# Reordering the hand-over from linear attention to the feed-forward network

**Profile.** The page is one execution under the profiler, slowest core; times in us unless marked ns, Lnnn a source line. Parts: engine busy times, 40 slices in busy tenths (PEclk is TensorE's granted clock), DMA queues, the critical chain, the costliest instruction groups (busy, mean ns, idle before and its releaser), DMA issues.

```text
span 2809.7 us, 50059 instructions; the slowest of 8 cores (2799.9 to 2809.7 us)
## 1 busy us (share of the span) xinstructions
PE 2743.0 (98%) x17224; PEld 1661.9 (59%) x17224; DVE 2148.3 (76%) x2709; ACT 1899.9 (68%) x3095; POOL 482.0 (17%) x1096
## 2 busy tenths in 40 slices
PE   7999999999889999999999999999999999999998
PEld 4444444444346666666666666666666666666665
DVE  6767777776877877877788777777887787778877
ACT  2223323333568878888888878888888788888886
POOL 1112112110011111122111111221111112211111
PEclk9999999999999999999999999999999999999999
DMA  8559988752635666676566667665666665666654
GB/s 240 153 105 152 162 127 160 138 124 67 215 106 177 192 200 192 182 199 185 176 190 191 204 188 202 177 181 182 187 193 198 194 208 175 180 181 184 186 193 150
DMA packets 326470, 491.53 MB, mean 175 GB/s; under 512 B 208464, under 2 KB 208592, under 8 KB 325712
## 3 DMA queue, kind: packets, MB, share of 16 engines
q1 hardware_dynamic: 315920, 469.47, 58.8%
q0 software_dynamic: 10304, 18.88, 5.5%
HBM read 400.19 MB, written 71.30 MB: 168 GB/s over the span
## 4 chain that ended last, share of the span: by engine, by line
PE 89%; DMA 3%; DVE 3%; issue 1%; SPq 1%; ACT 1%; POOL 0%; DVEq 0%; POOLq 0%; ACTq 0%
PE bk L360 31%; PE bk L378 31%; PE bk L340 8%; PE bk L243 7%; PE bk L264 7%; PE bk L275 5%; DMA xnT<-xn 2%; DVE prod L516 1%; PE bk L292 1%; DVE den L518 1%; SPq L1141 1%; DMA wkf<-wk_n 1%; DMA qscr<-qn 0%; DVE qn L531 0%; PE bk L327 0%
## 5 line engine op out<-in xcount | busy, mean ns | idle before, releaser
L360 PE MATMUL bk<-xnF,w 128*128 128x256 bf16 x8192 | 938.7, 273 | 15.6 <-DMA xnF<-xn 10.9
L378 PE MATMUL bk<-w2r,yb 128*128 128x512 bf16 x4096 | 925.3, 379 | 0.0
L360 PEld LDWEIGHTS bk<-xnF,w 128*128 128x128 bf16 x8192 | 802.2, 98 | 165.2 <-issue 18.5
L899 ACT ACTIVATE kbuf<-bk,b1s 128x256 int32<-128x256 f32 x1024 | 425.7, 471 | 364.0 <-PE bk L360 363.7
L378 PEld LDWEIGHTS bk<-w2r,yb 128*128 128x128 bf16 x4096 | 400.8, 98 | 435.9
L602 DVE TENSOR_TENSOR y1b<-y1b,y0b 128x1024 f32<-128x1024 f32 x256 | 312.6, 1221 | 247.0 <-ACT y1b L918 242.8
L607 DVE TENSOR_TENSOR jbi<-jbi,y1b 128x1024 f32<-128x1024 int32 x256 | 313.6, 1225 | 8.8
L611 DVE SCALAR_TENSOR_TENSOR jbi<-jbi,y0b 128x1024 f32<-128x1024 f32 x256 | 313.1, 1223 | 6.6
L910 ACT ACTIVATE segb<-kbuf,cst 128x1024 int32<-128x1024 int32 x256 | 294.7, 1151 | 7.3
L918 ACT ACTIVATE y1b<-segb,cst 128x1024 f32<-128x1024 int32 x256 | 290.6, 1135 | 0.0
L916 ACT ACTIVATE y0b<-segb 128x1024 f32<-128x1024 int32 x256 | 269.6, 1053 | 4.2
(11 more groups left out here) (104 smaller groups left out, 2338.0 us busy)
## 6 DMA issues: line engine op xcount, KB each, us to landing
w2r<-w2scr SPq DMA_DIRECT2D x512, 512.0 KB, 4.9
xr<-xin SPq DMA_DIRECT2D x128, 512.0 KB, 8.1
yout<-rr SPq DMA_DIRECT2D x64, 512.0 KB, 3.3
qscr<-qn SPq DMA_DIRECT2D x64, 256.0 KB, 6.3
w2scr<-w_d POOLq DMA_DIRECT2D x32, 256.0 KB, 8.9
mscr<-mst SPq DMA_DIRECT2D x32, 256.0 KB, 4.8
msb<-mscr SPq DMA_DIRECT2D x16, 512.0 KB, 11.0
wkf<-wk_n SPq DMA_DIRECT2D x4, 1024.0 KB, 12.8
```

What stands on the lines that cost most here:

```text
L360: ins = pe.matmul(HB[a][:, sub * 256:sub * 256 + 256], lhsT=w1[:, d * FF + fc * 128:d * FF + fc * 128 + 128], rhs=xnF[j % 2][:, d, :], sta ...
L378: ins = pe.matmul(ACC[n], lhsT=yb[q % 3][:, f * 256 + s2 * 128:f * 256 + s2 * 128 + 128], rhs=w2r[pr % 6][:, (f % 2) * D + hf * 512:(f % 2 ...
L899: ins = a.activation(out=kbuf[g % 2][:, o:o + 256], in_=HB[h][:, sub * 256:sub * 256 + 256], func=AF.Identity, scale=256.0, bias=b1s[:, fc ...
```

**Timings so far.**

- time, median of 3 runs: 2809.29 us (2806.7 to 3360.51)
- profiled execution: 2811.57 us, span 2809.7 us
- PE busy: 2743.0 us (98%)
- DVE busy: 2148.3 us (76%)
- ACT busy: 1899.9 us (68%)
- spans of the eight cores: 2799.9 to 2809.7 us
- granted TensorE clock, mean: 0.992 to 0.993

**Task.**

```python
def attn(x):                                   # linear attention
    Q, K, V = heads(Wq, bq), heads(Wk, bk), heads(Wv, bv)
    Qf, Kf = relu(proj(Q, P)) + 1e-6, relu(proj(K, P)) + 1e-6
    KV = einsum('bhnf,bhnd->bhfd', Kf, V)      # per sequence and head
    denom = einsum('bhnf,bhf->bhn', Qf, Kf.sum(axis=2)) + 1e-6
    return (einsum('bhnf,bhfd->bhnd', Qf, KV) / denom) @ Wo.T + bo
def ffn(x):                                    # values rounded to 1/256
    h = fix(x @ w1 + b1)
    h = fix(piecewise_linear_gelu(h))
    return fix(h @ w2 + b2)
x = x + layernorm(attn(layernorm(x)))
x = x + layernorm(ffn(layernorm(x)))
```

**Change tried.** TAIL = 48 splits off the last 16 Q tiles. They get feature, product and scaled buffers of their own and alternate between other PSUM banks; the last sequence's diagonal, K sum and mask move ahead on VectorE; o_proj(0, *) and what follows it come three steps earlier; quads 0 to 2 of W1 stand between the last three Q projections; the VectorE work of the last two Q tiles stands in the quad loop; the DMA casts of W1 and W2 are spread over more tiles; the loads of x2 tiles 2 and 3, of W2 and of b2 move. Buffers of the second phase change places. Cut to its core:

```diff
+TAIL = NT - 16
-        qr = [sb(f"qr{i}", 168.25 + 2 * i, D, BF16) for i in range(2)]
-        prod = [sb(f"prod{i}", k, D, F32) for i, k in enumerate((28, 186.25))]
-        qn = [sb(f"qn{i}", 174.25 + 2 * i, D, BF16) for i in range(2)]
+        qr = [sb(f"qr{i}", k, D, BF16) for i, k in enumerate((168.25, 170.25, 136, 138))]
+        prod = [sb(f"prod{i}", k, D, F32) for i, k in enumerate((28, 160, 190.25))]
+        qn = [sb(f"qn{i}", k, D, BF16) for i, k in enumerate((174.25, 176.25, 140, 142))]
...
         def q_banks(r):
-            return (6, 7) if r >= NT - 15 and r % 2 else (0, 1)
+            if r < TAIL or r % 2:
+                return (0, 1)
+            return (6, 7) if r < NT - 2 else (4, 5)
+        def q_feat(r):
+            return qr[r % 2 + (2 if r >= TAIL else 0)]
+        def q_scaled(r):
+            return qn[r % 2 + (2 if r >= TAIL else 0)]
+        def q_prod(r):
+            if r >= TAIL and r % 2 == 0:
+                return prod[1]
+            return prod[2 if r >= NT - 7 else 0]
...  TensorE
                 if g == 0:
-                    pe.wait_ge(sem("qe"), 2 * NT - 1 + a)
+                    pe.wait_ge(sem("qe"), 2 * (NT - 4) + a + 1)
...
+                if t == NT + 5:
+                    o_proj(0, 0)
                 if t == NT + 8:
-                    o_proj(0, 0)
-                if t == NT + 11:
                     o_proj(0, 1)
+                if t >= NT + 14:
+                    w1_mm(t - NT - 14, 0)
+                    w1_mm(t - NT - 14, 1)
             for g in range(NG + LAG):
-                if g < NG:
+                if LAG <= g < NG:
                     w1_mm(g, 0)
                     w1_mm(g, 1)
...  VectorE
+            def q_product(r):
+                if r == TAIL:
+                    v.wait_ge(sem("kvmm"), NT)
+                    v.wait_ge(sem("kso"), 2 * BCORE)
+                else:
+                    v.wait_ge(sem("dsum"), r - 1)
+                if r == NT - 7:
+                    v.wait_ge(sem("mk"), BCORE)
+                v.tensor_tensor(out=q_prod(r), in0=q_feat(r), in1=ksbc, op=ALU.mult)._wait_ge(
+                    sem("qe"), 2 * r + 2).then_inc(sem("prodP"), 1)
...
-            for t in range(1, NT + 18):
+            for t in range(1, NT + 16):
+                if t == NT + 2:
+                    kv_mask(s)
+                if t == NT + 4:
+                    kv_t_out(s)
+                if t == NT + 7:
+                    x2_add(0, 0)
+                if t == NT + 8:
+                    x2_norm(0, 0)
+                if t == NT + 10:
+                    x2_add(0, 1)
+                if t == NT + 11:
+                    x2_norm(0, 1)
                 if t >= 18:
                     q_den(t - 18)
+                if t == NT:
+                    ksum_diag(s)
+                if t == NT + 1:
+                    ksum_out(s)
...
-                if t == NT + 4:
+                if t == NT - 1:
                     centre_bo()
-                if t == NT + 10:
-                    x2_add(0, 0)
-                if t == NT + 12:
-                    x2_norm(0, 0)
-                if t == NT + 13:
-                    x2_add(0, 1)
-                if t == NT + 15:
-                    x2_norm(0, 1)
             for g in range(NG + LAG):
                 if 1 <= g <= NG:
                     gelu_z(g - 1)
                     gelu_y(g - 1)
+                if 1 <= g <= 2:
+                    q_den(NT - 3 + g)
+                    q_norm(NT - 3 + g)
...  ScalarE
-                if 17 <= t <= NT + 2:
+                if 17 <= t <= NT:
                     q_seed(t - 17)
-                if NT + 2 <= t < NT + 16:
-                    q_seed(t - 16)
...
+                if t >= NT:
+                    q_seed(t - 16)
+                if t == NT + 6:
+                    o_square(0, 0)
+                if t == NT + 9:
+                    o_square(0, 1)
...
             for g in range(NG + LAG):
+                if g == 1:
+                    q_seed(NT - 1)
                 if 1 <= g <= NG:
                     gelu_y01(g - 1)
+                if 1 <= g <= 2:
+                    q_out(NT - 3 + g)
...  GpSimd: casts, 64 of them at t = 12 to 62, were at t = 16 to 51
+                if 12 <= t < 60 and t % 3 < 2:
+                    cast_w2((t - 12) // 3 * 2 + t % 3)
+                if 16 <= t < 63 and (t - 16) % 3 < 2:
+                    cast_w1((t - 16) // 3 * 2 + (t - 16) % 3)
...  DMA issue
             def load_x2(m):
+                elif m >= 2:
+                    y.wait_ge(sem("q0"), 512)
+                    y.wait_ge(sem("q1"), 512)
...
-                if t == NT:
-                    for m in range(4):
-                        load_x2(m)
+                if t == NT - 2:
                     y.wait_ge(sem("qmm"), 90)
                     y.dma_start(out=bot, in_=bo_d.to_broadcast([128, D])).then_inc(sem("bo"), 16)
+                if t == NT:
                     for k in range(4):
                         load_m(0, k)
-                if t == NT + 1:
                     load_q(0)
-                    for n in range(4):
-                        load_w2(n)
+                    for m in range(2):
+                        load_x2(m)
...
+                if t in (NT + 3, NT + 5):
+                    load_w2(t - NT - 3)
+                    load_w2(t - NT - 2)
+                if t in (NT + 8, NT + 11):
...                  transposes of xnF[0], were at NT + 13 and NT + 16
+                if t == NT + 9:
+                    load_q(1)
+                if t == NT + 16:
+                    y.wait_ge(sem("qmm"), 2 * NT)
+                    y.dma_start(out=b2t, in_=b2_d.to_broadcast([128, D])).then_inc(sem("b2"), 16)
+            load_w2(4)
+            load_w2(5)
+            for m in (2, 3):
+                load_x2(m)
```

More of the change, by code:

```diff
@@ L100, in build_program @@
               for i in range(2)]
-        qr = [sb(f"qr{i}", 168.25 + 2 * i, D, BF16) for i in range(2)]
-        prod = [sb(f"prod{i}", k, D, F32) for i, k in enumerate((28, 186.25))]
-        qn = [sb(f"qn{i}", 174.25 + 2 * i, D, BF16) for i in range(2)]
+        qr = [sb(f"qr{i}", k, D, BF16) for i, k in enumerate((168.25, 170.25, 136, 138))]
+        prod = [sb(f"prod{i}", k, D, F32) for i, k in enumerate((28, 160, 190.25))]
+        qn = [sb(f"qn{i}", k, D, BF16) for i, k in enumerate((174.25, 176.25, 140, 142))]
         bkb = sb("bkb", 178.25, D, F32)
-        bqb = sb("bqb", 182.25, D, F32)
-        bvb = sb("bvb", 186.25, D, F32)
+        bvb = sb("bvb", 182.25, D, F32)
+        bqb = sb("bqb", 186.25, D, F32)
         kvs = sb("kvs", 190.25, 8 * 129, F32).rearrange("p (c j) -> p c j", j=129)
@@ L124, in build_program @@
         w2r = [sb(f"w2r{i}", k, 2 * D, BF16) for i, k in enumerate((80, 84, 88, 92, 190.25, 194.5))]
[L125 to L128, removed]
+        rr = [sb(f"rr{i}", 96 + 4 * i, D, F32) for i in range(2)]
+        y0b = [sb(f"y0b{i}", 112 + 4 * i, D, F32) for i in range(2)]
+        y1b = sb("y1b", 120, D, F32)
+        kbuf = [sb(f"kbuf{i}", k, D, I32) for i, k in enumerate((124, 200.5))]
         jbi = sb("jbi", 148, D, I32)
@@ L139, in build_program @@
         bot = sb("bot", 152, D, F32)
-        b2t = sb("b2t", 108, D, F32)
+        b2t = sb("b2t", 104, D, F32)
         idb = sb("idb", 204.5, 128, BF16)
@@ L301, in ksum_bc @@
                 for hf in range(2):
-                    pe.matmul(bk[(2 if s < BCORE - 1 else 6) + hf], lhsT=one,
+                    pe.matmul(bk[(2 if s < BCORE - 1 else 4) + hf], lhsT=one,
                               rhs=kvb[:, 4 * hf:4 * hf + 4, :], start=True, stop=True).then_inc(sem("ksmm"), 1)
@@ L306, in kv_transpose @@
                 pe.wait_ge(sem("mk"), s + 1)
+                if s == BCORE - 1:
+                    pe.wait_ge(sem("kso"), 2 * BCORE)
                 if s:
@@ L324, in m_mm @@
                         pe.wait_ge(*m_evicted(s, c - 1, hf))
-                    elif hf:
-                        pe.wait_ge(sem("kve"), 3 * s + 1)
                     i = pe.matmul(bk[(2 if s < BCORE - 1 else 4) + hf], lhsT=kvT[:, c * 128:c * 128 + 128],
@@ L499, in ksum_out, with ksum_eps @@
                     v.wait_ge(sem("dsum"), 16 * s)
-                    v.wait_ge(sem("dadd"), 16 * s)
                 for hf in range(2):
                     v.tensor_copy(out=ksbc[:, hf * 512:hf * 512 + 512],
-                                  in_=bk[(2 if s < BCORE - 1 else 6) + hf])._wait_ge(
+                                  in_=bk[(2 if s < BCORE - 1 else 4) + hf])._wait_ge(
                         sem("ksmm"), 2 * s + hf + 1).then_inc(sem("kso"), 1)
+            def ksum_eps(s):
+                if s:
+                    v.wait_ge(sem("dadd"), 16 * s)
                 v.reduce_sum(out=qc, in_=ksbc.rearrange("p (h j) -> p h j", h=16), axis=AX)._wait_ge(
@@ L508, in ksum_out @@
                                 op1=ALU.add)._wait_ge(sem("qc"), 2 * s + 1).then_inc(sem("qc"), 1)
-            def q_den(r):
```

(119 more changed lines are left out.)

**Outcome.** The kernel needs nearly the same time, 0.42% less.

The changed kernel takes 2799.07 us (median of 7 runs; 2809.29 before); the ratio is 0.9958, with a 95% interval of 0.9948 to 0.9969. Executions in which the cores of a die were granted a clearly lower clock than the others (such as the 3232 and 3360 us) are left out of every ratio here and of every median under Experiments.

What follows compares the result with a forecast made beforehand. TensorE was taken to bound both phases. Gains of 5, 9, 4 and 3 us in the hand-over, less about 2 lost again, made 19 us: 2790 us expected, between 2780 and 2802 us, with 0.98 for within 2%.

Steps and rivals of the forecast that it cites:

- Only the hand-over can change, by at most some 28 us: Attention to feed-forward hand-over: TensorE, busy 98% of the span, loses some 28 us there, the most that can return: 1%.
- VectorE stands behind the gaps, by a late Q store and by 4.15 us a tile: Hand-over: a normalisation waits 4.73 us for a qn store; a Q tile costs VectorE 4.15 us, TensorE needs 3.46.
- 5 us back from the first gap: TensorE's 6.85 us gap before the transposes of K'V: 5 us of it come back.
- 9 us from the second, before the first W1 product: TensorE's 9.29 us gap before the first W1 product: 9 us come back.
- 4 us from the waits behind it: Waits of the W1 groups behind the second gap, 3.19 us in one place: 4 us come back.
- 3 us of the low clock: Stretches of the hand-over at the low clock: 3 us come back.
- About 2 us lost again to b2 and to the late x2 tiles: Accumulator seeds wait for b2, loaded after the last Q product; x2 tiles 2 and 3 load after the last Q store.
- The forecast of 19 us: Whole kernel: the net gain expected from the hand-over, 19 us, giving 2790 us.
- The rival that was named: First GELU groups: VectorE, with two Q tiles and a late x2 load, starves W2 products; near 2815 us.

**Why the time came out as it did.**

**The main cause.** The change made the hand-over between the phases 12.1 us shorter (119.2 to 107.1 us, mean of eight cores), since the work of VectorE, and the DMA issues that wait for it, no longer held back what TensorE needed next; 2809.29 us became 2799.07. Added to the kernel before one at a time, three parts like those of the change shorten the hand-over so: loads kept out of the way of the Q stores 3.8 us; the mask of the last K'V ahead of the Q tile 2.3 us; the attention output of block 0 three tiles forward 6.8 us. These add up to 12.9, of 15.6 that the change gives when its end is put back (all Q tiles finished ahead of the first W1 product). That the parts add was not run, and the first two shorten the same gap. What the rest of the change gives (buffers of their own, the centring of bo taken out of the tail, 2.1 us of VectorE by its rows) was not run alone either.

**What ate the rest.** The change also put four accumulator seeds (copies of the bias b2 to where the W2 products are summed) where they wait for the load of b2: ScalarE stood 6.58 us, TensorE 7.86 us. The load was issued behind the store of the last Q tile but one, and that tile had just been moved behind the first GELU group of VectorE. With the load alone issued ahead of that store the two waits fell to 3.60 and 4.86 us and the hand-over by 4.9 us; with the seeds alone moved behind the GELU of quad 2 both waits were gone, the hand-over was 97.1 us, 10.0 us shorter, and the kernel took 2790.35 us. Some 3 us of these 10.0 are lost again a little later, to a wait for the late x2 tiles. The Trainium skill, page "PSUM — Partial Sum Buffer", section "Engine vs sequencer instructions", calls ScalarE's queue strictly first in, first out. The trace agrees: the GELU of quad 2 ran only behind the seeds, at 796.02 us, though its W1 product had been through since 789.

Step by step, on the slowest core of each profile:

- *Only the hand-over can change, by at most some 28 us.* Right: the mean span of the eight cores fell by 12.7 us, their hand-over by 12.1. The lines of the slowest core give 29.2 us for what was lost, 23.6 of waits and 5.6 of the low clock. With the seeds moved as well, 22.1 us came back up to the first W2 product, and 19.1 up to the thirteenth group of them.
- *VectorE stands behind the gaps, by a late Q store and by 4.15 us a tile.* Right for the first gap: with the mask alone moved, it went from before the transposes to one step behind them (5.85 us, for VectorE). Missed was why the store was late: its issue stood behind a transposing load that held the queue for 8.22 us and four W2 loads, and it then took 8.72 us to land. Half right for the second gap: the last x2 normalisation ended at 787.7 us, but its transpose was issued only at 792.33, behind the store of a later Q tile; with the attention output moved forward alone, and VectorE's 4.15 us a tile as before, the gap fell from 9.29 to 2.61 us.
- *5 us back from the first gap.* It gave 7.6: waits of 6.85, 1.30 and 1.37 us before, one of 1.93 after.
- *9 us from the second, before the first W1 product.* It gave 4.5. The transposes came early enough, but TensorE then waited 0.93 and 1.55 us for ScalarE and 2.32 us for the last W1 load in the same stretch.
- *4 us from the waits behind it.* The two, 1.57 and 3.19 us, are gone: 4.8.
- *3 us of the low clock.* By the lines of the same shapes at either speed, 5.6 us were lost before and 1.9 after (behind the wait for b2): 3.7.
- *About 2 us lost again to b2 and to the late x2 tiles.* This is the step that failed, by its size. It cost 7.9 us ahead of W1 quad 3. The prediction had the b2 load wait for the last Q product; it waits in addition for the store of a Q tile that the change itself delays. Late x2 tiles cost TensorE nothing visible here; they appear, with 2.25 us, once the seeds are out of the way.

The lines of TensorE before that these sums use, beside those shown further up:

```profile
708.62 0.59 PE L302 MATMUL bk<-kvb,one 128*128 128x512 bf16 x2 [1.30 <-DVE kvb L492]
714.04 10.52 PE L275 MATMUL bk<-wqp,xnT 128*128 128x512 bf16 x48 [1.37 <-ACT bk L789]
732.21 6.09 PE L275 MATMUL bk<-wqp,xnT 128*128 128x512 bf16 x16
805.96 3.65 PE L360 MATMUL bk<-xnF,w 128*128 128x256 bf16 x32 [1.57 <-ACT kbuf L899]
812.79 5.06 PE L360 MATMUL bk<-xnF,w 128*128 128x256 bf16 x32 [3.19 <-ACT kbuf L899]
```

These terms come to 12.7 us, against 12.0 between the two traces. The forecast of 19 us was right in its sign and its mechanism, and the 10 us measured are just over half of it; the b2 wait is most of what is missing. That the four gains come to 20.6 us, against 21 in the forecast, is partly luck: the first gap gave 2.6 us more than its term and the second 4.5 us less. The rival that was named, VectorE with its two Q tiles starving the W2 products, did not show: with the seeds moved, W1 quads 2 and 3 and the first W2 product ran without a wait of TensorE.

**What stays open.** The interleaving of W1 quads with the last Q tiles, which the change's words name, brought no net gain as built: with it put back the hand-over was 3.5 us shorter than with the full change; the b2 wait went with it, and waits of 1.56 and 3.69 us for the GELU stood in its place. What it would be worth against an end in the old order that has its seeds moved too was not run. The times of the full change, of the one with the old end order and of the one with b2 first have overlapping intervals (0.9958, 0.9942, 0.9954 of the kernel before); only the eight-core hand-overs, one execution each, set them apart.

**What to carry to other kernels.**

Where one queue issues all DMAs in order, list what stands ahead of each load and not only what the load itself needs: three of the waits here (Q store, W1's transposes, b2) were issues behind an unrelated store or load. Before an operation is put ahead of others on an in-order engine, ask when its slowest input arrives; four seeds that nobody needed yet waited 6.58 us and held up a GELU behind them. At a hand-over, compare the kernels from a fixed event to a fixed event on all cores: that told apart by 3.5 us what whole times, with 95% intervals 0.2 to 0.45% wide, could not. Put the second event far enough behind: here a wait that one variant had just past it made a gain of 6.9 us look like 10.0.

**What the runs showed of the hardware.**

The issue of one transposing load of Q occupied SP's queue for 8.13 to 10.51 us on the eight cores of the kernel before, behind four x2 loads and others; with two of the x2 loads moved behind it, for 3.64 to 6.42 us; in the changed kernel, where all four come later, for 3.13 to 4.72 us. What in those loads lengthens the issue was not run. Issues of plain loads and stores took 0.3 to 0.7 us each.

A wait of TensorE can cost more than its length. The W1 group of 32 products behind the wait of 7.86 us took 5.55 us, against 3.65 us for the same shapes elsewhere, the one behind a wait of 1.57 us in the kernel before among them, and the mean granted clock from 790 to 800 us was 0.71, between full speed (2.4 GHz) and the lower level (1.2 GHz).
